# Attention with a routed feed-forward: units of pairs that end at 26, 28 and 31, written-out tails, GpSimd in another order, and padding rows in place of an emptied buffer

**Trace summary.** The page is one execution under the profiler, slowest core; times in us unless marked ns, Lnnn a source line. Parts: engine busy times, 40 slices in busy tenths (PEclk is TensorE's granted clock), DMA queues, the critical chain, the costliest instruction groups (busy, mean ns, idle before and its releaser), DMA issues.

```text
span 291.4 us, 8975 instructions
## 1 busy us (share of the span) xinstructions
PE 249.6 (86%) x3178; PEld 194.5 (67%) x3178; DVE 227.2 (78%) x682; ACT 171.4 (59%) x336; POOL 139.9 (48%) x161
## 2 busy tenths in 40 slices
PE   8589999999899889889788996129999999999970
PEld 2247777766667656666556775104699999999970
DVE  7637869998989999987969794334678999999960
ACT  2449786785775847757626542000357888888830
POOL 2932340731923935927805707475035545455551
PEclk9959999999999999999979799558999999999997
DMA  6999999999999998000000000011412222222100
GB/s 209 319 219 279 222 238 264 212 268 262 270 278 283 274 274 188 20 12 12 30 2 9 30 3 29 12 46 46 85 45 54 68 66 77 68 67 67 45 32 0
DMA packets 49611, 36.32 MB, mean 125 GB/s; under 512 B 3087, under 2 KB 45460, under 8 KB 49568
## 3 DMA queue, kind: packets, MB, share of 16 engines
q1 hardware_dynamic: 46864, 31.11, 46.8%
q0 software_dynamic: 2272, 4.27, 4.6%
q10 hardware_dynamic: 432, 0.38, 0.5%
HBM read 14.11 MB, written 22.09 MB: 124 GB/s over the span
## 4 chain that ended last, share of the span: by engine, by line
PE 69%; DVE 16%; issue 8%; POOL 4%; POOLq 1%; ACT 1%; DVEq 0%; ACTq 0%
PE ps L918 12%; PE ps L929 11%; PE ps L821 8%; PE ps L832 8%; PE ps L808 6%; PE ps L781 4%; PE ps L857 4%; PE ps L804 3%; PE ps L899 3%; DVE mx L582 3%; PE ps L786 3%; DVE Pr L599 3%; PE ps L884 2%; POOL rows_dram L377 2%; PE ps L911 1%
## 5 line engine op out<-in xcount | busy, mean ns | idle before, releaser
L428 POOL DMA_INDIRECT out<-ot,G x39 | 37.8, 970 | 44.8 <-DVE ot L770 29.8
L456 ACT ACTIVATE PT<-ps 128x512 f32<-128x512 f32 x64 | 34.9, 595 | 36.3 <-PE ps L832 36.2
L582 DVE TENSOR_REDUCE mx<-ps 128x16 f32<-128x1024 f32 x32 | 39.1, 1222 | 19.1 <-PE ps L808 19.1
L409 POOL TENSOR_TENSOR row<-ve,half 128x8 f32<-128x8 f32 (+2 forms) x9 | 13.8, 1528 | 65.0 <-DVE ve L701 65.0
L470 ACT ACTIVATE Pr<-Pr,rowany 128x1024 f32<-128x1024 f32 x32 | 36.7, 1148 | 10.8 <-DVE Pr L599 10.6
L821 PEld LDWEIGHTS ps<-VB,PT 128*64 128x64 f32 x1024 | 33.4, 137 | 14.4 <-issue 14.3
L395 POOL TENSOR_TENSOR Kb<-KT,hmask 128x512 f32<-128x512 f32 x32 | 33.3, 1046 | 13.5 <-PE ps L808 8.7
L599 DVE TENSOR_TENSOR Pr<-ps,mx 128x1024 f32<-128x1024 f32 x32 | 38.9, 1216 | 0.1
L821 PE MATMUL ps<-VB,PT 128*64 128x18 f32 x1024 | 36.8, 212 | 2.2 <-issue 0.8
L377 POOL DMA_INDIRECT rows_dram<-row,posi x32 | 32.5, 1016 | 8.4 <-issue 8.0
L832 PE MATMUL ps<-ident,Pr 128*128 128x128 f32 x256 | 35.9, 284 | 0.7 <-issue 0.7
(11 more groups left out here) (131 smaller groups left out, 437.6 us busy)
## 6 DMA issues: line engine op xcount, KB each, us to landing
rows_dram<-empty SPq DMA_DIRECT2D x32, 528.0 KB
WA<-in_wpk SPq DMA_DIRECT2D x8, 578.0 KB
G<-rows_dram SPq DMA_DIRECT2D x39, 66.0 KB
X<-in_x SPq DMA_DIRECT2D x8, 256.0 KB, 7.7
C<-in_ctxT SPq DMA_DIRECT2D x8, 256.0 KB, 6.9
XT<-in_xT SPq DMA_DIRECT2D x8, 256.0 KB, 6.6
out<-ot,G POOLq DMA_INDIRECT x39
rows_dram<-row,posi POOLq DMA_INDIRECT x32
```

The source lines that it names most:

```text
L428: g.indirect_dma_start(out=out, out_offset=bass.IndirectOffsetOnAxis(ap=G[:, q, D + 1:D + 2].bitcast(I32), axis=0), in_=ot[:, q, :], in_of ...
L456: a.activation(PT[:, p % 2, 512 * m:512 * m + 512], ps[:, 4 + m, :], ACT.Copy).then_inc(freed[4 + m], 1)
L582: v.tensor_reduce(out=mx[:, i % 2, :], in_=psS.rearrange("p g (i k) -> p g i k", k=S), axis=AX.X, op=ALU.max).then_inc(s_mx, 1)
```

**Old kernel.**

| what | before |
|---|---|
| median of 3 runs | 296.07 us |
| profiled execution | 293.15 us, span 291.4 us |
| busy: TensorE, VectorE, ScalarE, GpSimd | 249.6, 227.2, 171.4, 139.9 us |
| chain that ended last | TensorE 69%, VectorE 16%, issue 8%, GpSimd 4% |
| DMA moved | 36.32 MB, of them 22.09 MB written |
| first and last row maximum of attention (VectorE L582) | 17.5 us, 169.7 us |
| first expert matmul (TensorE L918) | 208.39 us |

**Computes.**

```python
x = x + attention(layernorm(x), ctx, ctx, mask)          # Wq, Wk, Wv, Wo with biases
router_logits = xt @ Wr + br
gates = max(softmax(router_logits)); idx = argmax(...)
xn = layernorm(xt) * ln_g + ln_b
h = relu(xn @ W1[idx] + b1[idx])                         # 128 -> 512
y = (h @ W2[idx] + b2[idx]) * gates                      # 512 -> 128
x = x + y
```

**Modification.** The units have other bounds: three pairs, then six units of four, two pairs (27, 28) and three (29 to 31). `unit_steps` states for each unit in which step each of its stages runs. The pipeline loop ends with step 31, and what is left is written out per engine. GpSimd's loop ends three steps earlier still, its reciprocal root comes at another place in a step, and its scatters are interleaved by hand in the tail. A few results move to other PSUM banks (3 and 7). The fills of the row buffer (32 DMAs of 528 KB) are gone: each expert's part is 128 rows longer, and when the totals are known, 128 padding rows are written behind each expert's last row, by four DMAs on each of two queues; the gathers wait for them.

```diff
+TE = T + P
...
-UNITS = [(GP * g, GP) for g in range(NG - 1)] + [(NP - 4, 3), (NP - 1, 1)]
+UNITS = [(0, 3)] + [(GP * g + 3, GP) for g in range(NG - 2)] + [(NP - 5, 2), (NP - 3, 3)]
...
+def unit_steps(u):
+
+    first, n = UNITS[u]
+    last = first + n - 1
+    at = dict(xb=last, onT=last + 2, o0=last + 3, o1=last + 4, scale=last + 5, pick=last + 6, ranks=last + 9)
+    if u == 0:
+        at.update(xb=last + 3, onT=last + 3, o0=last + 4)
+    if u == NU - 4:
+        at.update(pick=last + 5, ranks=last + 6)
+    if u == NU - 3:
+        at.update(o1=last + 3, scale=last + 4, pick=last + 4, ranks=last + 5)
+    return at
...
-    rows = nc.dram_tensor("rows_dram", [E * T + P, RW], F32).ap()
-    blocks = rows[0:E * T, :].rearrange("(e j t) c -> j t e c", e=E, t=P)
+    rows = nc.dram_tensor("rows_dram", [E * TE + P, RW], F32).ap()
...
             for e in range(E):
-                fill(16 + 2 * e)
-                fill(17 + 2 * e)
                 sp.dma_start(WA[:, e:e + 1, :], wpk[e:e + 1].rearrange("e p n -> p e n")).then_inc(s_we, 16)
 
+            sp.wait_ge(s_end, 1)
+            for e in range(E // 2, E):
+                end = sp.value_load(ends[0:1, e:e + 1], min_val=0, max_val=TE * e + T)
+                sp.dma_start(rows[bass.ds(end, P), :], empty[:]).then_inc(p_out[e], 16)
             for u in range(NU - UR, NU):
                 sp.wait_ge(r_out[u % UR], rows_out(u))
...
                 if s < E:
-                    source = rows[T * s:T * s + P, :]
+                    sp.wait_ge(p_out[s], 16)
+                    source = rows[TE * s:TE * s + P, :]
```

GpSimd, loop and tail (`send` scatters pairs `ks` of unit `u`, `rstd2` is the root of L409, `base_rows` the addition of L404, `head_blocks` the masked keys of L395):

```diff
-            for i in range(FIRST, LAST):
...
+            for i in range(FIRST, NP - 3):
...
+                if (u := unit_at(i - 1, "scale")) is not None:
+                    rstd2(u)
+                    token_ids(u)
                 if 0 <= i + 2 < NP:
...
+                    head_blocks(i + 2)
+                if (u := unit_at(i, "xb")) is not None:
+                    base_rows(u)
+                for u, (first, n) in enumerate(UNITS[:NU - 5]):
+                    k = i - (first + n - 1 + 11)
+                    if 0 <= k < n:
+                        send(u, [k])
+            head_blocks(NP - 1)
+            base_rows(NU - 1)
+            send(NU - 5, [0, 1, 2, 3])
+            send(NU - 4, [0])
+            rstd2(NU - 3)
+            token_ids(NU - 3)
+            send(NU - 4, [1, 2, 3])
+            send(NU - 3, [0])
+            rstd2(NU - 2)
+            token_ids(NU - 2)
+            send(NU - 3, [1, 2, 3])
+            send(NU - 2, [0])
+            rstd2(NU - 1, 1, 2)
+            rstd2(NU - 1, 0, 1)
+            token_ids(NU - 1)
+            send(NU - 2, [1])
+            send(NU - 1, [0, 1, 2])
```

TensorE's tail:

```diff
+            attend(NP - 2)
+            transpose_p(NP - 1)
+            transpose_o(NU - 1, "onT", part(NU - 1, 0))
+            attend(NP - 1)
+            project_o(NU - 1, 0)
+            transpose_o(NU - 1, "onT1", part(NU - 1, 1))
+            rank(NU - 2)
+            project_o(NU - 1, 1)
+            spin(12)
+            rank(NU - 1)
             pe.wait_ge(s_seen, NU)
+            await_read(pe, "o0", NU - 1)
             mm(ps[0:1, 7, 0:E], ones[:, 0:1], oh[:, NU % 2, 0, :], start=True, stop=True).then_inc(s_tot, 1)
             spin(30)
```

More of the change, by code:

```diff
@@ L174, in build @@
         cnti = sb("cnti", [1, E], I32)
+        ends = sb("ends", [1, E], I32)
         blki = sb("blki", [1, E], I32)
@@ L209, in build @@
         s_empty, s_last = sem("empty_row"), sem("last_block_emptied")
-        s_fill = [sem(f"rows_emptied{u}") for u in range(4)]
+        s_end = sem("expert_ends")
         s_const, s_cdve, s_tab = sem("consts"), sem("dve_consts"), sem("table_steps")
@@ L233, in build @@
         o_out = [sem(f"result_out{u}") for u in range(R)]
+        p_out = [sem(f"padding_out{e}") for e in range(E)]
         b_tx, b_xg, b_up = sem("b_transposed"), sem("b_xT"), sem("b_up")
@@ L295, in _ @@
             sp.wait_ge(s_empty, 2)
-            sp.dma_start(rows[E * T:E * T + P, :], empty[:]).then_inc(s_last, 16)
+            sp.dma_start(rows[E * TE:E * TE + P, :], empty[:]).then_inc(s_last, 16)
             for g in range(4, NG):
-                for j in range(4):
-                    fill(4 * (g - 4) + j)
                 load_x(g)
@@ L379, in scatter @@
                                      oob_is_err=False).then_inc(r_out[r], 16)
[L381 to L388, removed]
-                if 0 <= i + 2 < NP:
[L390 to L422, removed]
@@ new lines, in base_rows @@
+            def base_rows(u):
+                first, n = UNITS[u]
+                for gr in groups_of(u):
+                    pool.wait_ge(x_in[gr], 16)
+                wait(pool, freed[6], nth("weights", 2) if u == 0 else 0)
+                if u >= 2:
+                    await_read(pool, last_o(u - 2), u - 2)
+                g.tensor_tensor(out=xb[:, u % 2, 0:n, E:OW], in0=X[:, first:first + n, :],
+                                in1=bo_e[:, None, E:OW].to_broadcast([P, n, D]), op=ALU.add).then_inc(s_xb, 1)
@@ new lines, in rstd2, with token_ids @@
+            def rstd2(u, lo=0, hi=2):
+                n = UNITS[u][1]
+                pool.wait_ge(s_ve2, 2 * u + 2)
+                g.tensor_tensor(out=row[:, u % UR, 0:n, OW + 3 + lo:OW + 3 + hi], in0=ve2[:, u % 2, 0:n, lo:hi],
+                                in1=half[:, None, lo:hi].to_broadcast([P, n, hi - lo]), op=ALU.pow).then_inc(s_rs2, 1)
+            def token_ids(u):
+                first, n = UNITS[u]
+                g.iota(row[:, u % UR, 0:n, OW + 1:OW + 2].bitcast(I32), pattern=[[P, n], [0, 1]], base=P * first,
+                       channel_multiplier=1).then_inc(s_tok, 1)
@@ new lines, in send, with head_blocks @@
+            def send(u, ks):
+                if ks[0] == 0:
+                    pool.wait_ge(s_nm2, u + 1)
+                    pool.wait_ge(s_tok, u + 1)
+                    pool.wait_ge(s_gate, u + 1)
+                    pool.wait_ge(s_pos, u + 1)
+                for k in ks:
+                    scatter(u, k)
+            def head_blocks(p):
+                pool.wait_ge(freed[7], nth("k", p // GP))
+                wait(pool, s_cdve, 3 if p == 0 else 0)
+                wait(pool, s_s, p - 2)
+                c = P * (p % GP)
+                g.tensor_tensor(out=Kb[:, p % 3, :, :],
+                                in0=KT[:, p // GP % 2, c:c + P][:, None, :].to_broadcast([P, 4, P]),
+                                in1=hmask[:, :, None].to_broadcast([P, 4, P]), op=ALU.mult).then_inc(s_kb, 1)
@@ new lines, in _ @@
+            for i in range(FIRST, NP - 3):
+                for gr in range(NG):
+                    if i == GP * gr - (8 if gr < 2 else 6):
+                        pool.wait_ge(s_ve1, gr + 1)
+                        wait(pool, s_xn, GP * (gr - 1))
+                        g.tensor_tensor(out=rs1[:, gr % 2, :], in0=ve1[:, gr % 2, :], in1=half[:, 0:1].to_broadcast([P, GP]),
+                                        op=ALU.pow).then_inc(s_rs1, 1)
+                        if gr == 0:
+                            more_consts()
+                if (u := unit_at(i - 1, "scale")) is not None:
+                    rstd2(u)
+                    token_ids(u)
+                if 0 <= i + 2 < NP:
+                    head_blocks(i + 2)
[5 more added lines that the diff above has]
+                        send(u, [k])
@@ L460, in _ @@
                     copy_v(i, 6)
[L461 to L466, removed]
+                if (u := unit_at(i, "onT")) is not None:
+                    copy_o(u, "onT", range(UNITS[u][1]))
                 if 0 <= i < NP:
@@ L496, in _ @@
                     a.activation(QT[:, gr % 2, :], ps[:, 7, :], ACT.Identity, bias=bqs[:, 0:1], scale=scale).then_inc(freed[7], 1)
[L497 to L501, removed]
+                if (u := unit_at(i, "pick")) is not None and u < NU - 2:
+                    gate_exp(u)
+            copy_p(NP - 1)
+            copy_o(NU - 1, "onT", part(NU - 1, 0))
+            gate_exp(NU - 2)
+            copy_o(NU - 1, "onT1", part(NU - 1, 1))
+            gate_exp(NU - 1)
+            act.wait_ge(s_end, 1)
+            for e in range(E // 2):
+                end = act.value_load(ends[0:1, e:e + 1], min_val=0, max_val=TE * e + T)
+                act.dma_start(rows[bass.ds(end, P), :], empty[:]).then_inc(p_out[e], 16)
             act.wait_ge(s_we, 128)
@@ L567, in moments2, with var_eps2 @@
                     v.bn_aggr(out=mv2[:, u % 2, k, :], in_=st2[:, k, :]).then_inc(s_ag2, 1)
+            def var_eps2(u):
+                first, n = UNITS[u]
+                dve.wait_ge(s_ag2, first + n)
+                wait(dve, s_rs2, u - 1)
+                v.tensor_scalar(ve2[:, u % 2, 0:n, 1], mv2[:, u % 2, 0:n, 1], EPS, None, ALU.add).then_inc(s_ve2, 1)
+                v.tensor_scalar(ve2[:, u % 2, 0:n, 0], mv2[:, u % 2, 0:n, 1], 1 + EPS, EPS * EPS, ALU.mult, ALU.add).then_inc(s_ve2, 1)
@@ new lines, in one_hot, with seen @@
```

(189 more changed lines are left out.)

233 lines of the change are left out of this document (96 added, 137 removed).

**Outcome.** Faster: a run takes 3.7% less time than it did.

The kernel after takes 279.19 us (median of 4 runs, 278.62 to 285.59), the one before 293.59 us (4 runs, with one more than above). The ratio is 0.963, 95% interval 0.952 to 0.973. Of every kernel some executions are a few per cent slower than its others (297.29 and 285.59 us here); all ratios and intervals leave them out, so they are not quotients of the medians. The span of the profiled execution falls from 291.4 to 276.9 us, by 14.5 us.

What follows compares the result with a forecast made beforehand. The prediction held attention to be filled by TensorE and the tail to be set by GpSimd's program order. From 296.07 us it took 13 (tail) and 1 (attention), giving 282, and chose 281 us, range 274 to 288.

Steps and rivals of the forecast that it cites:

- its two terms: The forecast's two savings: 13 us between the last scores and the first expert matmul, and 1 us in attention.
- Attention gives 1 us: Attention loop: GpSimd's new order and the missing fills have little to give where TensorE is busy; 1 us counted.
- TensorE's 18.67 busy us of 20: Attention between 80 and 100 us, kernel before: TensorE's busy time, given for why little can be gained there.
- two logits scalings held up by 1.8 us at most: Attention, kernel before: the only delays counted, from which the 1 us gain was taken.
- The missing fills give nothing: Attention: the saturated DMA queues are behind work that doesn't wait for them, so removing the fills has little to give.
- The tail gives 13 us: Last scores to first expert matmul: GpSimd's order sets its end; last scatter at 189 to 190 us, not 202.7.
- The padding writes are hidden: End of the tail: eight padding writes go out with the last scatters, 2.6 us on two queues at 0.65 us an issue.
- The expert stage is unchanged: Stage behind the first expert matmul: 82 us with TensorE busy for 73.37, keeps its work.

**Why the total was right and its two terms were wrong.**

The forecast was 281 us, made of 13 us from the tail and 1 us from attention; 279.2 us was measured. The two errors cancelled: attention gave 11.1 us and the tail 3.6 us, so that the sum came out by luck. It was also taken from 296.07 us, while the execution of the kernel before that was profiled took 293.15.

**Attention gives 1 us: wrong, it was the main cause.** GpSimd's new program order in the attention loop stops it from holding VectorE up, and TensorE waits for VectorE. With that order alone (and the steps of layer norm 1, which moved with it), in the kernel before, the 20 steps from the row maximum of pair 8 to that of pair 28 (counted from 0) took 92.05 us in place of 102.85, and the kernel 286.2 us; with the old order put back in the kernel after they took 102.5 in place of 91.73, and the time was 294.9 us. With the new order kept and one useless product per unit added on GpSimd they took 98.9 us. The step that failed was to take TensorE's 18.67 busy us of 20 for the bound and to count only "two logits scalings held up by 1.8 us at most". VectorE was busy for 18.26 of those 20 us, and part of that was waiting that the profile counts as busy: ten instructions that need 0.15 to 0.2 us each took 13.75 us. The sign was there in the profile before: one line whose calls last 152 ns at least, 159 ns at the median and 1803 ns at most. Two such calls were counted; the other eight, most of them of other lines (1.95, 1.77, 1.67 us), were not looked for.

What holds VectorE: its operations on two SBUF operands stand until GpSimd's masked keys, its addition or the added product end (96.78 and 96.75 us; with the product added for the purpose, 101.38 and 101.33 us). Row maxima and softmax shifts, which read PSUM, keep their 1.22 us beside the same GpSimd operations. The Trainium skill, SBUF — State Buffer, section "Who interferes with whom", says that VectorE and GpSimd share one pair of SBUF ports as an exclusive lock, that a VectorE instruction with two SBUF inputs contends with a GpSimd instruction that reads SBUF and not with one that only writes it, and that one in a 2-port mode, which an addition of a constant can enter, contends with GpSimd. The runs mostly agree: the comparison with two SBUF inputs took 1.49 us beside a product and 0.17 us beside a memset, and the addition of a constant took 0.99 us beside the memset. They differ in one case: beside GpSimd's root of four elements, which reads SBUF too (94.69 to 95.74 us in the kernel before), a product with two SBUF inputs kept its 0.16 us (94.90), and the next one, begun at 94.98, was held through the rest of the root and through the masked keys behind it.

**The missing fills give nothing (the 1 us was put down to the order): mis-sized.** With their traffic put back into a scratch tensor the new kernel took 283.3 us, 4.1 more, and 3.4 more from pair 8 to pair 28, though no engine waits for a DMA there. In the kernel before, with GpSimd's new order and all its fills, the same stretch was nearly as short (92.05 us) as without fills (91.73); why the traffic costs something in one kernel and hardly anything in the other stays open.

**The tail gives 13 us: mis-sized, it gave 3.6.** The last scatter ended at 187.9 us (forecast 189 to 190), and 5.95 us passed from there to the first expert matmul (forecast 5.7). But with attention 11 us ahead the 17 scatters began at 154.45 us, not at 161, and the end did not follow: GpSimd waited 8.1 us for VectorE between them. In GpSimd's written-out tail the residual addition of the last unit stands in front of all scatters and waits 8.5 us for VectorE; four ready scatters stand idle behind it; after five scatters comes the root at 160.56 us, for which VectorE idles 5.0 and TensorE 5.2 us, and the granted clock, 1.00 up to 164 us, is 0.50, the level of 1.2 GHz, from 168 to 180 us and averages 0.75 from 160 to 193.8 us. With only those four scatters moved in front of the addition the kernel took 272.3 us, 6.9 less, and the stretch from pair 28 to the first expert matmul 43.0 us in place of 49.1 (before the change 52.7). The new tail needs the new order, too: with the old order put back in the kernel after, this stretch took 52.0 us. I had counted scatters and roots and not asked what the first item of the list waits for.

**The padding writes are hidden: right.** Four on each of two queues are issued between 184.7 and 188.4 us (0.92 us each, not 0.65), beside the last scatters; the first gather follows at 190.06, after the queue's own wait of 1.4 us, which the last scatter ends. **The expert stage is unchanged: right**, 83.0 and 83.1 us.

**What to carry to other kernels.**

Ask for least, median and longest time of VectorE's small instructions, not only for group sums: a call that takes ten times its median was here waiting inside its busy time, and what GpSimd ended at its end told for whom. An in-order engine's list should follow the order in which inputs become ready, its first item above all; ready work behind a waiting item costs time on other engines too, where they hang on what comes after. And a forecast whose sum is right should still be checked term by term.

**What the runs showed that was not expected.**

With the DMA engines at their limit (share 1.14), TensorE stopped inside rows of matmuls without waits, once for 1.34 us, and was busy for 45.23 of 48 us where it is busy for 48.00 without that traffic. The profile page of the kernel before lists two DMA queues of the kind "instruction" (0.43 and 0.14 MB); that TensorE's instructions come late by them would fit, but no run tests it. A VectorE comparison that began at 100.94 us in the kernel before, during a scatter (100.46 to 101.47), was held from its start to the end of the masked keys that followed, while an operation of the same kind beside a scatter alone (106.28 us in the kernel after) kept its 0.18 us; what it waited for during the scatter stays open, as in the like case of the root above.
